# Two graph-attention layers on one core: a second even head per graph turned by DMA transposes, scores of two pairs issued together, a reordered start and end

## The chip, the core and the metric

The kernel runs on one core of one Trainium2 chip. The time is the device time of one execution in microseconds (us); the number that counts is the median over runs. TensorE is called PE in the rows, its weight loads PEld, VectorE DVE, ScalarE ACT, GpSimd POOL, SyncE (which here issues every DMA) SP.

## What is computed

32 graphs of 256 nodes with 256 features pass through two attention layers, each followed by a residual addition and a layer norm. Layer 0 also normalises its input first (gamma, beta) and always lets a node see itself. Cut to what matters:

```python
h = layernorm(x) * gamma + beta                        # layer 0 only
q, k, v = heads(h @ Wqkv)                              # 8 heads of 64 in layer 0, 4 in layer 1
s = where(adj, q @ k.T * 64 ** -0.5, -1e9)             # 256 x 256 per head
x = layernorm(x + (softmax(s) @ v) @ Wout + b)
```

All products are made in fp16 pairs: every fp32 operand is split into a high part and a low part (what the high part leaves), and a product is three fp16 matmuls, high by high, high by low, low by high.

## The kernel before

Every engine has a program written out by hand, with semaphores between them. The work is staged graph by graph. `over_graphs` runs iterations j = -3 to 66: layer 0 is graphs 0 to 31, layer 1 graphs 32 to 63 (the same 32 inputs again, kept in `mid`). The first 7 iterations and those around the change of layer are written out (peeled); the rest of each layer is a hardware loop of two iterations per pass. In iteration j each engine does attention for graph j, pair of heads by pair of heads (4 pairs in layer 0, 2 in layer 1), and beside it "works" of neighbouring graphs: the projections of graph j+1 (QK of each pair, V), the output product OUT of graph j-2. The plans of the layers place a work at a slot; `works(it, slot)` on TensorE, `high_parts` on ScalarE and `low_parts` on VectorE follow them.

One pair of heads goes this way. `scores` on TensorE writes the two heads' 256 x 256 scores into `score_ps[p % 2]` (two PSUM banks, so pairs p and p+2 share them). `mask_pair` on VectorE adds the mask that GpSimd made (`masks`) and takes the row maximum. `exponentials` on ScalarE writes `prob` (fp32). The probabilities must then be turned, since softmax(s) @ v needs them with keys on the partitions:
- the odd head of a pair is split while still unturned: `odd_high` on ScalarE, `odd_low` on VectorE or, for the pairs in `POOL_ODD`, on GpSimd; then SP issues one DMA transpose (`transpose_odd`) into `oddT`;
- the even head is turned by four fp32 transposes on TensorE (`transpose_even`) into the one PSUM bank `probT_ps`, which `even_high` (ScalarE) and `even_low` (VectorE) split; the pairs in `MOVED` instead go the way of the odd head (`moved_high` on ScalarE, `moved_low` on VectorE, `transpose_even` on SP, into `evenT`). Before, MOVED has pair 3 of layer 0 alone.

`values` on TensorE multiplies with v (48 small matmuls a pair, two heads), `invert_sums` and `normalise_pair` on VectorE divide by the row sums, `split_attention` (ScalarE, GpSimd) and `transpose_attention` (SP) prepare OUT, `residual`, `finish_statistics` and `finish_output` end the graph. The values of a pair come two pairs after its scores.

The order around the change is the one of the calls in the five functions `iteration`. In layer 0, per half iteration (p = 0 or 2), TensorE issues scores(p), values(p-2), works(2p), scores(p+1), the transposes of the even head of p, works(2p+1), works(2p+2), values(p-1), works(2p+3). Each engine works its list strictly in order. Two projections may be in PSUM (`work_ps`): work n waits until work n-2 has been read.

At the start SP loads x of graphs 0 and 1, gamma, beta, then all query and key weights of layer 0 (four transfers of 256 KB), and so on; TensorE runs 30 fp32 transposes of a unit matrix (`warm_up`), turns the first input and runs 8 more. The weights are staged in `mid` and split by ScalarE and VectorE (`split_weights`, by the table `split_after`). At the end, the last pair's odd head takes the DMA way like all others, and `turn_last` turns the last attention output on TensorE.

## Time and profile before

| | |
|---|---|
| runs before | 948.09, 948.5, 949.95 us; median 948.5 us |
| profiled execution | 949.48 us, of which the span from first to last instruction is 947.8 us |
| busy share of the span | PE 96%, PEld 76%, DVE 92%, ACT 88%, POOL 76% |
| DMA | 125.53 MB, its queue's packets 67.5% of the 16 engines' time |
| mean granted TensorE clock | 0.986 of full |

A window shows each engine's busy time in a stretch. Busy time of PE counts each matmul from its start to its modelled end, and these overlap, so 100% busy means no gap longer than a matmul's own tail; what the engine can do is read from the distance between starts.

### The profile page before, as it was taken

The numbers are of one execution on the slowest core, as the hardware profiler recorded it, in microseconds if no ns is written. First come the engines' busy times: TensorE is split into PE (matmuls) and PEld (weight loads), VectorE is DVE, ScalarE is ACT, GpSimd is POOL, SyncE is SP. The second block draws the span as 40 slices with busy tenths as digits, with TensorE's granted clock in tenths as the row PEclk, the third lists the DMA queues.
The fourth block names the chain that finished last, engine by engine and source line by source line (L and its number), as shares of the span: only waits on it lengthen the run. The fifth ranks groups of instructions, "written<-read, shape, count | busy, mean of one in ns | idle before, by whom it ended". The sixth has DMA issues, their size and how long they took to land. (4 is left out here: it accounts for less than half of the span.)

```text
span 947.8 us, 36994 instructions
## 1 busy us (share of the span) xinstructions
PE 907.7 (96%) x11822; PEld 717.8 (76%) x11822; DVE 869.2 (92%) x2963; ACT 835.9 (88%) x1800; POOL 720.5 (76%) x871
## 2 busy tenths in 40 slices
PE   7889999999999999999999999989999999999985
PEld 5567777777777777777777778778888888888863
DVE  4899999999999999999999999989999999999984
ACT  4788989998999899899989999888899999999973
POOL 4467777887777787778778776687788888888853
PEclk8999999999999999999999999999999999999996
DMA  7378776666666666666666676768767676767763
GB/s 200 76 126 130 127 128 134 127 132 130 134 127 136 130 133 125 135 133 130 133 130 133 125 135 125 116 124 121 145 139 151 139 151 143 148 144 146 150 122 84
DMA packets 443382, 125.53 MB, mean 132 GB/s; under 512 B 422080, under 2 KB 443072, under 8 KB 443328
## 3 DMA queue, kind: packets, MB, share of 16 engines
q1 hardware_dynamic: 443328, 124.84, 67.5%
q8 instruction: 30, 0.49, 0.2%
q14 instruction: 24, 0.20, 0.1%
HBM read 16.25 MB, written 8.39 MB: 26 GB/s over the span
## 5 line engine op out<-in xcount | busy, mean ns | idle before, releaser
L883 ACT ACTIVATE prob<-score_ps,low_max 128x256 f32<-128x256 f32 x768 | 312.9, 477 | 42.5 <-DVE low_max L1143 41.5
L1143 DVE CUSTOM_DVE_ANT_0 score_ps<-score_ps,mask 128x256 f32<-128x256 f32 x768 | 302.7, 457 | 19.1 <-issue 9.5
L1227 PE MATMUL work_ps<-hT,w_hi 128*128 128x256 f16 x1536 | 261.2, 274 | 4.8 <-DMA hT<-h_split 2.8
L1227 PE MATMUL work_ps<-hT,w_lo 128*128 128x256 f16 x768 | 210.5, 274 | 0.0
L690 POOL TENSOR_TENSOR attn_split<-attn,attn_split 128x512 f16<-128x512 f32 x95 | 114.4, 1204 | 70.0 <-ACT attn_split L839 69.3
L706 POOL TENSOR_TENSOR prob_split<-prob,prob_split 128x512 f16<-128x512 f32 x96 | 111.7, 1164 | 73.2 <-ACT prob_split L867 73.2
L1227 PEld LDWEIGHTS work_ps<-hT,w_hi 128*128 128x128 f16 x1536 | 143.3, 98 | 23.3 <-DVE y L1021 2.3
L1227 PE MATMUL work_ps<-wo_hi,attnT 128*128 128x256 f16 x768 | 138.6, 276 | 0.3 <-DVE qk_lo L1004 0.2
L1004 DVE SCALAR_TENSOR_TENSOR qk_lo<-work_ps,qk_hi 128x512 f16<-128x512 f32 x192 | 130.8, 681 | 8.3 <-ACT qk_hi L793 8.3
L1227 PE MATMUL work_ps<-w_hi,hT 128*128 128x512 f16 (+1 forms) x512 | 133.8, 326 | 0.0
L793 ACT ACTIVATE qk_hi<-work_ps 128x512 f16<-128x512 f32 x192 | 115.4, 602 | 10.6 <-PE work_ps L1227 10.2
L867 ACT ACTIVATE prob_split<-prob 128x512 f16<-128x512 f32 x192 | 122.2, 637 | 2.1
L717 POOL TENSOR_SCALAR mask<-adj_in 128x512 f32<-128x512 uint8 x64 | 123.3, 1926 | 0.0
L858 ACT ACTIVATE probT_hi<-probT_ps 128x512 f16<-128x512 f32 x160 | 95.2, 595 | 28.0 <-PE probT_ps L1322 26.8
L1322 PE MATMUL probT_ps<-ident,prob 128*128 128x128 f32 x640 | 105.1, 287 | 11.9 <-ACT prob L883 7.2
L1121 DVE TENSOR_TENSOR probT_lo<-probT_ps,probT_hi 128x512 f16<-128x512 f32 x160 | 109.4, 684 | 1.8 <-ACT probT_hi L858 1.8
L1143 DVE DVE_READ_ACCUMULATOR2_ANT low_max<- 128x1 f32 x768 | 109.8, 143 | 0.0
L1307 PE MATMUL score_ps<-qk_hi 64*128 64x256 f16 x768 | 106.6, 274 | 0.0
L1227 PE MATMUL work_ps<-wo_lo,attnT 128*128 128x256 f16 x384 | 105.8, 276 | 0.0
L1307 PE MATMUL score_ps<-qk_lo,qk_hi 64*128 64x256 f16 x768 | 104.6, 269 | 0.0
L1307 PE MATMUL score_ps<-qk_hi,qk_lo 64*128 64x256 f16 x768 | 104.6, 269 | 0.0
L1322 PEld LDWEIGHTS probT_ps<-ident,prob 128*128 128x128 f32 x640 | 67.5, 141 | 46.6 <-issue 38.9
(89 smaller groups left out, 2541.4 us busy)
## 6 DMA issues: line engine op xcount, KB each, us to landing
mid<-in_x SPq DMA_DIRECT2D x32, 256.0 KB, 2.8
out<-y_out SPq DMA_DIRECT2D x32, 256.0 KB, 2.4
adj_in<-in_adj SPq DMA_DIRECT2D x64, 64.0 KB, 2.1
oddT<-prob_split SPq DMA_TRANSPOSE x192, 3.1
attnT<-attn_split SPq DMA_TRANSPOSE x95, 3.2
mid<-in_wqkv SPq DMA_DIRECT2D x4, 256.0 KB, 6.2
hT<-h_split SPq DMA_TRANSPOSE x63, 3.1
mid<-in_wqkv SPq DMA_DIRECT2D x1, 512.0 KB, 7.8
```

The costliest lines, as they stand in the source:

```text
L690: nc.gpsimd.tensor_tensor(attn_split[b][:, :, 1, :], attn[b][:, :, :], attn_split[b][:, :, 0, :], ALU.subtract).then_inc(attn_lo_done, 1)
L706: nc.gpsimd.tensor_tensor(prob_split[p % 2][:, 1], prob[p % 2][1][:, :, :], prob_split[p % 2][:, 0], ALU.subtract).then_inc(odd_lo_done[p ...
L717: nc.gpsimd.tensor_scalar(mask[g.par][:, :, :], adj_in[g.par][:, :, :], BIG, BIG, ALU.mult, ALU.subtract).then_inc(mask_raw if g.layer is ...
L793: e = nc.scalar.activation(qk_hi[:, qk_place(g, c.index), :], ps[:, :], ACT.Copy, scale=1 / WSCALE)
L867: nc.scalar.activation(prob_split[p % 2][:, 0], prob[p % 2][1][:, :, :], ACT.Copy).then_inc(odd_hi_done, 1)
L883: e = nc.scalar.activation(prob[p % 2][b][:, qt, :], score_ps[p % 2][b][:, qt * NODES:(qt + 1) * NODES], ACT.Exp, bias=low_max[:, p % 2, b ...
L1004: e = nc.vector.scalar_tensor_tensor(out=qk_lo[:, qk_place(g, c.index), :], in0=ps[:, :], scalar=1 / WSCALE, in1=qk_hi[:, qk_place(g, c.in ...
L1121: nc.vector.tensor_tensor(probT_lo[p % 2][:, :, :], in_two(probT_ps), probT_hi[p % 2][:, :, :], ALU.subtract).then_inc(probT_lo_done, 1)
L1143: e = nc.vector.tensor_tensor_reduce(sc, sc, mask[g.par][:, qt, :], -SCALE, BIG, ALU.add, ALU.min, low_max[:, p % 2, b, qt:qt + 1])
L1227: m = nc.tensor.matmul(dst, a, b, start=n == 0, stop=n == len(mms) - 1)
L1307: m = nc.tensor.matmul(score_ps[p % 2][b][:, qt * NODES:(qt + 1) * NODES], q[rows, at, qt * P:(qt + 1) * P], k[rows, at, NODES:], start=n ...
L1322: m = nc.tensor.transpose(probT_ps[:, at:at + P], prob[p % 2][0][:, qt, kt * P:(kt + 1) * P], ident[:, :])
```

## The change

The changed kernel computes the same. It does five things.

1. `MOVED` of layer 0 becomes pairs 1 and 3: the even head of pair 1 is no longer turned by TensorE (four transposes per graph fewer, 32 graphs) but split unturned and turned by one more DMA transpose per graph. ScalarE makes its high half (`moved_high` in place of `even_high`), GpSimd its low half (`POOL_MOVED`, a new `moved_low` there) in place of VectorE's `even_low`.
2. In layer 0, TensorE issues scores(p) and scores(p+1) one behind the other; VectorE masks both with one low part between them. In layer 1, only the transposes of the graph before stand between the two pairs' scores. All five lists are reordered to suit: GpSimd's `add_bias` and `masks` come earlier in layer 0 and later in layer 1; on VectorE `normalise_pair` follows `invert_sums` at once for pairs 0 and 2; SP's transposes of the attention output move behind or ahead of the odd head's.
3. Start: the query and key weights of pair 0 are loaded first (four transfers of 64 KB), then x of graph 1, then the other pairs' (four of 192 KB); the weight pieces are split elsewhere in the first iterations (`split_after`); the input's statistics for graph 1 come after h_in of graph 0. On ScalarE the high part of pair 1's weights now stands ahead of the first input's.
4. `warm_up` runs 30 and later 4 ordinary fp16 matmuls 128 x 512 on a tile of ones in place of 30 and 8 transposes.
5. End: for the last pair of the last graph the odd head is turned by TensorE as well (`turn_last_odd`), split by ScalarE and VectorE out of PSUM, with no DMA; six matmuls without use follow on TensorE (`keep_busy`).

The diff, cut to its core (left out: the semaphores' declarations, the guards `is_last_pair` in `odd_high`, `odd_low` and SP's `transpose_odd`, the wait for `last_odd_lo` in `values`, and the order of layer 1 on SP, GpSimd, ScalarE and VectorE):

```diff
@@ -50,8 +50,10 @@
-WARM_UP, WARM_AGAIN = 30, 8
-MOVED = ((3,), ())
+KEEP_BUSY = 6
+WARM_UP, WARM_AGAIN = 30, 4
+POOL_MOVED = (1,)
+MOVED = ((1, 3), ())
...
@@ -418,16 +423,16 @@
-        split_after = {(-2, 2): pieces[:2], (-2, 3): pieces[2:V_PIECE], (-1, 1): pieces[V_PIECE:OUT_PIECE],
-           (-1, 3): pieces[OUT_PIECE:OUT_PIECE + 2],
-           **{(j, 3): pieces[OUT_PIECE + 2 + j:OUT_PIECE + 3 + j] for j in range(3)}}
+        split_after = {(FIRST_J, 0): pieces[:1], (-2, 2): pieces[1:2], (-2, 3): pieces[2:V_PIECE],
+           (-1, 1): pieces[V_PIECE:OUT_PIECE], (-1, 2): pieces[OUT_PIECE:OUT_PIECE + 1],
+           **{(j, 3): pieces[OUT_PIECE + 1 + j:OUT_PIECE + 2 + j] for j in range(PEEL)}}
...
@@ -577,51 +591,57 @@
     if it.layer is LAYER0:
         for p in (0, 2):
             if p == 2:
+                transpose_attention(last, 1)
+            transpose_odd(Graph(it, 0), p)
+            if p == 2:
                 transpose_input(Graph(it, 2))
             if p == 0:
                 if not it.fixed or it.j >= -1:
                     load_input(Graph(it, 3))
-            transpose_odd(Graph(it, 0), p)
+                transpose_attention(last, 0)
+                transpose_even(Graph(it, 0), p + 1)
+            transpose_odd(Graph(it, 0), p + 1)
             if p == 2:
-                transpose_attention(last, 1)
                 transpose_even(Graph(it, 0), p + 1)
             if p == 0:
-                transpose_attention(last, 0)
                 load_adjacency(Graph(it, 2))
-            transpose_odd(Graph(it, 0), p + 1)
...
 for tile, row in ((gamma_b, gamma), (beta_b, beta)):
     sp.dma_start(tile[:, :], row.partition_broadcast(P)).then_inc(affine_loaded, DMA)
-for k in range(2):
-    rows = wqkv0[:, k * LAYER0.inner:(k + 1) * LAYER0.inner]
-    for e in range(ET):
-        sp.dma_start(of_role(stage0, LAYER0, k)[:, e],
-                     rows[e * P:(e + 1) * P].rearrange("p (r n) -> p r n", n=P)).then_inc(
-                         qk_weights_loaded, DMA)
+load_queries_keys(0, P, first_weights_loaded)
+load_input(Graph(iteration_of(0), 1))
+load_queries_keys(P, LAYER0.inner, qk_weights_loaded)
...
@@ -700,11 +721,20 @@
+def moved_low(g, p):
+
+    if not g.live or p not in POOL_MOVED:
+        return
+    k = g.which(p)
+    pool.wait_ge(even_hi_done[k], g.n + 1)
+    nc.gpsimd.tensor_tensor(even_split[k][:, 1], prob[p % 2][0][:, :, :], even_split[k][:, 0],
+                            ALU.subtract).then_inc(even_lo_done[k], 1)
...
@@ -751,27 +781,28 @@
     if it.layer is LAYER0:
         input_statistics(after_next)
         split_attention(last, 0)
+        add_bias(last)
+        masks(it)
+        odd_low(Graph(it, 0), 1)
+        moved_low(Graph(it, 0), 1)
+        split_attention(last, 1)
         if after_next.live and after_next.layer is LAYER0:
             affine(after_next)
-        odd_low(Graph(it, 0), 1)
         finish_statistics(finished_graph(it))
         split_input(after_next)
-        split_attention(last, 1)
-        masks(it)
         odd_low(Graph(it, 0), 3)
-        add_bias(last)
...
@@ -856,10 +887,16 @@
+    if is_last_pair(g, p):
+        act.wait_ge(last_odd_turned, 1)
+        act.wait_ge(values_done, g.pair(p) - 1)
+        act.sem_inc(act_passed, 1)
+        nc.scalar.activation(oddT[p % 2][:, 0], turned_odd(), ACT.Copy).then_inc(last_odd_hi, 1)
...
@@ -931,47 +968,51 @@
     if it.layer is LAYER0:
         for p in (0, 2):
-            high_parts(it, 2 * p - 1)
             if p == 2:
-                split_input(Graph(it, 2))
-            even_high(*pairs_back(it, p + 1, 2))
+                split_attention(last, 1)
+            if p == 0:
+                split_attention(last, 0)
             exponentials(Graph(it, 0), p, 0)
             exponentials(Graph(it, 0), p, 1)
             high_parts(it, 2 * p)
+            split_weights(it, p)
             odd_high(Graph(it, 0), p)
-            if p == 2:
-                split_attention(last, 1)
-                finish_output(finished_graph(it), (0,))
-            if p == 0:
-                split_attention(last, 0)
-            split_weights(it, p)
-            if p == 0:
-                norm_input(Graph(it, 2))
             even_high(Graph(it, 0), p)
             high_parts(it, 2 * p + 1)
             exponentials(Graph(it, 0), p + 1, 0)
+            if p == 2:
+                split_input(Graph(it, 2))
+            exponentials(Graph(it, 0), p + 1, 1)
+            even_high(Graph(it, 0), p + 1)
             high_parts(it, 2 * p + 2)
             split_weights(it, p + 1)
+            odd_high(Graph(it, 0), p + 1)
             if p == 2:
                 moved_high(Graph(it, 0), p + 1)
+            if p == 0:
+                moved_high(Graph(it, 0), p + 1)
+            high_parts(it, 2 * p + 3)
+            if p == 0:
+                norm_input(Graph(it, 2))
+            if p == 2:
+                finish_output(finished_graph(it), (0,))
                 finish_output(finished_graph(it), (1,))
-            exponentials(Graph(it, 0), p + 1, 1)
-            odd_high(Graph(it, 0), p + 1)
...
@@ -1174,44 +1224,45 @@
         for p in (0, 2):
             mask_pair(Graph(it, 0), p)
-            even_low(*pairs_back(it, p + 1, 2))
+            low_parts(it, 2 * p - 1)
+            mask_pair(Graph(it, 0), p + 1)
+            low_parts(it, 2 * p)
+            split_weights(it, p)
             invert_sums(*pairs_back(it, p, 2))
-            low_parts(it, 2 * p - 1)
             normalise_pair(*pairs_back(it, p, 2))
-            low_parts(it, 2 * p)
+            low_parts(it, 2 * p + 1)
             odd_low(Graph(it, 0), p)
-            mask_pair(Graph(it, 0), p + 1)
-            low_parts(it, 2 * p + 1)
+            if p == (0 if it.fixed and it.j == FIRST_J else 2):
+                input_statistics(Graph(it, 3))
+            even_low(Graph(it, 0), p)
             odd_low(Graph(it, 0), p + 1)
-            even_low(Graph(it, 0), p)
+            even_low(Graph(it, 0), p + 1)
             invert_sums(*pairs_back(it, p + 1, 2))
             low_parts(it, 2 * p + 2)
             normalise_pair(*pairs_back(it, p + 1, 2))
+            output_statistics(it, 2 * p + 2)
             if p == 2:
                 moved_low(Graph(it, 0), p + 1)
-            output_statistics(it, 2 * p + 2)
-            if p == (0 if it.fixed and it.j == FIRST_J else 2):
-                input_statistics(Graph(it, 3))
-            split_weights(it, p)
             split_weights(it, p + 1)
...
@@ -1322,6 +1373,23 @@
+    if is_last_pair(g, p):
+        turn_last_odd(g, p)
+
+def turn_last_odd(g, p):
+
+    pe.wait_ge(probs, g.head(2 * p) + 2)
+    for qt in range(NT):
+        for kt in range(NT):
+            m = nc.tensor.transpose(turned_odd()[:, qt, kt, :], prob[p % 2][1][:, qt, kt * P:(kt + 1) * P],
+                                    ident[:, :])
+    m.then_inc(last_odd_turned, 1)
+    keep_busy(KEEP_BUSY)
+
+def keep_busy(count):
+
+    for _ in range(count):
+        nc.tensor.matmul(score_ps[1][1][:, :], qk_hi[:, 0, 0:P], qk_hi[:, 0, :], start=True, stop=True)
 def values(g, p):
...
@@ -1375,11 +1446,11 @@
             scores(Graph(it, 0), p)
-            transpose_even(*pairs_back(it, p + 1, 2))
+            scores(Graph(it, 0), p + 1)
+            works(it, 2 * p)
             values(*pairs_back(it, p, 2))
-            works(it, 2 * p)
-            scores(Graph(it, 0), p + 1)
             transpose_even(Graph(it, 0), p)
+            transpose_even(Graph(it, 0), p + 1)
             works(it, 2 * p + 1)
             works(it, 2 * p + 2)
             values(*pairs_back(it, p + 1, 2))
@@ -1387,11 +1458,12 @@
         scores(Graph(it, 0), p)
-        transpose_even(*pairs_back(it, p + 1, 2))
+        if Graph(it, -1).layer is LAYER1:
+            transpose_even(*pairs_back(it, p + 1, 2))
+        scores(Graph(it, 0), p + 1)
         values(*pairs_back(it, p, 2))
         works(it, 2 * p)
         works(it, 2 * p + 1)
-        scores(Graph(it, 0), p + 1)
         transpose_even(Graph(it, 0), p)
         values(*pairs_back(it, p + 1, 2))
         works(it, 2 * p + 2)
...
@@ -1400,7 +1472,7 @@
     for _ in range(count):
-        nc.tensor.transpose(value_ps[:, 0:P], ident[:, :], ident[:, :])
+        nc.tensor.matmul(score_ps[1][1][:, :], qk_hi[:, 0, 0:P], qk_hi[:, 0, :], start=True, stop=True)
```

How the order moves on TensorE: the head of layer 0's loop. `score_ps` are the scores of a pair (six rows a pair), `work_ps` a work, `probT_ps` the transposes, `value_ps` the values. Before, from the end of the V projection to the start of OUT:

```order
L1227 MATMUL work_ps<-w_hi,hT 128x512
L1298 REGISTER_ALU
L1307 MATMUL score_ps<-qk_hi 128x256 x2
L1307 MATMUL score_ps<-qk_lo,qk_hi 128x256 x2
L1307 MATMUL score_ps<-qk_hi,qk_lo 128x256 x2
L1307 MATMUL score_ps<-qk_hi 128x256 x2
L1307 MATMUL score_ps<-qk_lo,qk_hi 128x256 x2
L1307 MATMUL score_ps<-qk_hi,qk_lo 128x256 x2
L1316 REGISTER_ALU
L1318 REGISTER_ALU
L1322 MATMUL probT_ps<-ident,prob 128x128 x4
```

Now, from the end of pair 0's scores to the V projection:

```order
L1358 MATMUL score_ps<-qk_hi,qk_lo 128x256 x2
L1349 REGISTER_ALU
L1358 MATMUL score_ps<-qk_hi 128x256 x2
L1358 MATMUL score_ps<-qk_lo,qk_hi 128x256 x2
L1358 MATMUL score_ps<-qk_hi,qk_lo 128x256 x2
L1358 MATMUL score_ps<-qk_hi 128x256 x2
L1358 MATMUL score_ps<-qk_lo,qk_hi 128x256 x2
L1358 MATMUL score_ps<-qk_hi,qk_lo 128x256 x2
L1325 REGISTER_ALU
L1278 MATMUL work_ps<-w_hi,hT 128x512
```

Scores follow scores twice a graph where a work stood between them, and transposes follow values, no longer scores.

GpSimd in layer 0's loop (`prob_split` is an odd head's low half, `even_split` the moved head's). Before, from the input's split to the bias:

```order
L681 TENSOR_TENSOR h_split<-h_in,h_split 128x2x2x128
L689 REGISTER_ALU
L690 TENSOR_TENSOR attn_split<-attn,attn_split 128x2x256
L713 ISA
L715 REGISTER_ALU
L717 TENSOR_SCALAR mask<-adj_in 128x512
L723 AFFINE_SELECT mask<-mask 128x512
L705 REGISTER_ALU
L706 TENSOR_TENSOR prob_split<-prob,prob_split 128x512
```

Now, from the first attention split on:

```order
L711 TENSOR_TENSOR attn_split<-attn,attn_split 128x2x256
L773 ISA
L776 ISA
L776 TENSOR_TENSOR x_res<-mid,bias 128x512
L743 ISA
L745 REGISTER_ALU
L747 TENSOR_SCALAR mask<-adj_in 128x512
L753 AFFINE_SELECT mask<-mask 128x512
L726 ISA
L727 TENSOR_TENSOR prob_split<-prob,prob_split 128x512
L735 REGISTER_ALU
L736 TENSOR_TENSOR even_split<-prob,even_split 128x512
```

Bias and mask now stand ahead of pair 1's odd head, and the new low half right behind it.

## Rows read from the trace of the kernel before

**Rows 1.** Windows: stretch, us, busy PE, PEld, DVE, ACT, POOL, clock, DMA share, GB/s

```profile
438.57:549.64 111.07, 109.84 (x1442) 85.15 (x1441) 105.11 (x369) 103.02 (x222) 87.67 (x109) 1.00 0.66 131
697.64:782.81 85.17, 85.17 (x1156) 70.63 (x1154) 83.05 (x281) 78.70 (x173) 71.04 (x82) 1.00 0.70 146
567.82:604.34 36.52, 36.52 (x482) 28.41 (x480) 33.91 (x119) 33.84 (x73) 25.55 (x32) 1.00 0.72 121
```

**Rows 2.** Timeline of POOL: the bias of three graphs running (start us, us)

```profile
438.57 1.27 POOL L746 TENSOR_TENSOR x_res<-mid,bias 128x512 f32<-128x512 f32 x1
457.35 1.27 POOL L746 TENSOR_TENSOR x_res<-mid,bias 128x512 f32<-128x512 f32 x1
475.60 1.27 POOL L746 TENSOR_TENSOR x_res<-mid,bias 128x512 f32<-128x512 f32 x1
```

**Rows 3.** Timeline of PE: a pair's scores between two works (start us, us)

```profile
577.61 0.27 PE L1227 MATMUL work_ps<-hT,w_lo 128*128 128x256 f16 x1
577.81 0.28 PE L1307 MATMUL score_ps<-qk_hi 64*128 64x256 f16 x2
...
578.37 0.27 PE L1307 MATMUL score_ps<-qk_hi,qk_lo 64*128 64x256 f16 x2
578.57 0.66 PE L1322 MATMUL probT_ps<-ident,prob 128*128 128x128 f32 x4
579.06 0.38 PE L1227 MATMUL work_ps<-hT,w_hi 128*128 128x256 f16 x2
```

**Rows 4.** Groups by line: the halves of a moved and of an unmoved head

```profile
L1121 DVE TENSOR_TENSOR probT_lo<-probT_ps,probT_hi 128x512 f16<-128x512 f32 x160 | 109.4, 684 | 1.8 <-ACT probT_hi L858 1.8
L858 ACT ACTIVATE probT_hi<-probT_ps 128x512 f16<-128x512 f32 x160 | 95.2, 595 | 28.0 <-PE probT_ps L1322 26.8
L849 ACT ACTIVATE even_split<-prob 128x512 f16<-128x512 f32 x32 | 19.9, 622 | 0.0
L706 POOL TENSOR_TENSOR prob_split<-prob,prob_split 128x512 f16<-128x512 f32 x96 | 111.7, 1164 | 73.2 <-ACT prob_split L867 73.2
```

**Rows 5.** Waits, whole span (us in total, times, longest us)

```profile
POOL prob_split L706 <- ACT prob_split L867: 73.2, 66, 6.5
POOL attn_split L690 <- ACT attn_split L839: 69.3, 67, 2.6
PE value_ps L1352 <- DMA oddT<-prob_split: 5.0, 6, 1.2
```

**Rows 6.** Timelines of DVE and POOL near 25 us; line L1129 (ns min/median/max)

```profile
24.68 1.19 DVE L1104 SCALAR_TENSOR_TENSOR wo_lo<-mid,wo_hi 128x1024 f16<-128x1024 f32 x1
24.85 1.08 POOL L649 TENSOR_TENSOR x_stats_vpe<-x_stats_mv,eps_t 128x2 f32<-128x2 f32 x1 [1.31 <-DVE x_stats_mv L996]
L1129 DVE TENSOR_TENSOR prob_split<-prob,prob_split x96: 681/682/1229, 30.0 to 927.6; 128x512 f16<-128x512 f32 x96
L649 POOL TENSOR_TENSOR x_stats_vpe<-x_stats_mv,eps_t x33: 191/197/1079, 4.8 to 942.7; 128x2 f32<-128x2 f32 x33
```

**Rows 7.** The start: timelines of PE and DVE, and a window (columns as rows 1)

```profile
1.89 5.98 PE L1403 MATMUL value_ps<-ident 128*128 128x128 f32 x30 [1.89 <-POOL v_hi L643]
13.64 0.61 PE L1227 MATMUL work_ps<-hT,w_hi 128*128 128x256 f16 x2 [0.73 <-DVE w_lo L1104]
26.39 0.43 DVE L1143 CUSTOM_DVE_ANT_0 score_ps<-score_ps,mask 128x256 f32<-128x256 f32 x1
10.00:15.00 5.00, 4.03 (x19) 3.26 (x20) 3.14 (x8) 3.37 (x7) 1.28 (x4) 0.54 1.04 323
```

**Rows 8.** The end: timelines of ACT, SP and PE

```profile
926.91 0.63 ACT L867 ACTIVATE prob_split<-prob 128x512 f16<-128x512 f32 x1
929.12 2.19 SPq L537 DMA_TRANSPOSE oddT<-prob_split  x1
933.45 0.21 PE L1352 MATMUL value_ps<-v_hi,probT_hi 128*128 128x65 f16 x1 [2.09 <-issue]
938.28 0.42 PE L1227 MATMUL work_ps<-wo_lo,attnT 128*128 128x256 f16 x1
```

93 lines of the change are left out of this document (60 added, 33 removed).

## The prediction, made blind

> **What bounds the kernel now.** I read the windows first, then the pace of the graphs, then TensorE's timeline, then groups and waits. In six graphs of layer 0, 111.07 us, TensorE is busy 109.84 us, VectorE 105.11, ScalarE 103.02, GpSimd 87.67; in nine graphs of layer 1, 85.17 us, TensorE is busy all the time [rows 1]. So a graph takes 111.07/6 = 18.51 us in layer 0 and 9.46 in layer 1. The bias of three graphs running stands 18.78 and 18.25 us apart [rows 2]: the first step holds the loop's branch, the second doesn't, and the two peeled graphs take 36.52/2 = 18.26 us each [rows 1]. 18.26 us without a gap on TensorE is what TensorE's own list costs; the loop adds 0.26 us a graph on the mean. TensorE is the bound in both layers. VectorE has 18.51 - 17.52 = 1.0 us a graph to spare in layer 0, ScalarE 1.3, GpSimd 3.9.
>
> What TensorE's list is made of shows around one pair's scores [rows 3]. The last matmul of the work before starts at 577.61 and holds the engine 0.11 us (the spacing within the scores is 0.11 too: six rows in five steps from 577.81 to 578.37), so the scores start 0.09 us after it could; the last of them ends at 578.48 and the transposes start at 578.57, again 0.09 us later. The four transposes take 0.49 us to the next start (579.06). The same holds at each of the four pairs of a graph.
>
> **The change, part by part.**
>
> *One even head less on TensorE.* 0.49 us a graph. ScalarE's high half changes from 595 to 622 ns, VectorE loses 684 ns, GpSimd gains a subtraction like its present one, 1164 ns [rows 4]. SP issues one more DMA transpose a graph.
>
> *Scores side by side.* Two exits and two entries a graph go: 4 x 0.09 = 0.36 us. The transposes now follow values instead of scores; no row shows that step. Between no gap and the 0.09 us that they have now, I take none, since the gap stands ahead of scores and behind them alike, so it seems to belong to them and not to what follows. That bound is worth 2 x 0.09 a graph, 5.8 us in all.
>
> TensorE's list comes to 18.26 - 0.49 - 0.36 = 17.41 us. Beside it stand VectorE with 17.52 - 0.68 = 16.84 us (96.7%), ScalarE with 17.17 + 0.03 = 17.20 (98.8%) and GpSimd with 14.61 + 1.16 = 15.77 (90.6%). The nearest row of an engine that full beside a TensorE without gaps is VectorE in layer 1, 83.05/85.17 = 97.5% [rows 1]. If ScalarE gets no fuller than that, the period is 17.20/0.975 = 17.64 us. I take the middle of 17.41 and 17.64, 17.53: 0.73 us a graph, times 32, **23.4 us**. Ends: TensorE's full gain, 0.85 x 32 = 27 us; and nothing, if ScalarE stays at today's 92.7% (17.20/0.927 = 18.55 us, above today's period).
>
> *GpSimd's longer list.* It runs in order and now waits 3.9 us a graph, nearly all of it for ScalarE's high halves [rows 5]. Its new list has 17.41 - 15.77 = 1.6 us to spare, so 2.3 us of waiting must vanish. Bias and mask, which wait for nothing recent, now stand where it would wait for pair 1's odd head, so they can fill that. I cost it at nothing; the cover is ScalarE running less far behind.
>
> *The port.* One small GpSimd operation took 1.08 us instead of its usual 0.2 while VectorE ran a subtraction with both operands in SBUF, 24.68 to 25.87 us; but VectorE's 96 subtractions of that kind have a median of 682 ns at a minimum of 681, with one of at most 1229 [rows 6]. So GpSimd may wait for VectorE, and VectorE hardly ever for GpSimd. I take nothing for the 32 new operations.
> The Trainium skill ("SBUF — State Buffer", section "SBUF: two separate sides") says that a VectorE operation with two SBUF inputs and a GpSimd operation that reads SBUF take one shared port pair as an exclusive lock: whoever starts first blocks the other for its whole length. The trace agrees for GpSimd waiting; what it would cost if VectorE were blocked as often is a rival below.
>
> *The new DMA transpose.* The queue is at 66% in layer 0 [rows 1]; nine transposes a graph where eight were, in a shorter period, come to at most 0.66 x 9/8 x 18.51/17.53 = 78%. The transfers of pair 1 feed its values half an iteration later. TensorE waited for odd heads 5.0 us in the whole run, six times [rows 5]. Zero, with 5 us as the upper end.
>
> *Layer 1.* The same instructions on TensorE, in another order; it has no gap to win there. VectorE's slack is 0.24 us a graph; an order that makes it wait as much again costs up to 0.24 x 32 = 8 us. Since each wait there has about half an iteration of cover, I take zero.
>
> *The start.* The first projection starts at 13.64 us with the granted clock at 0.54 in that window, the low level, after 6 us of transposes that had not raised it; the first mask operation comes at 26.39 [rows 7], behind a weight split of 1.19 us [rows 6] and another. The bytes ahead of the last query weights are the same, and ScalarE now takes pair 1's weights ahead of the first input, so the first projection starts no earlier. But if the wide matmuls raise the clock, one and a half projections of 12 matmuls, now at twice 0.11 us each, run at 0.11 (2 us), and the splits ahead of the mask go elsewhere. I take **3 us**. Ends: the 30 wide matmuls take, at four times 0.11 or twice 0.11 us each, 6.6 to 13 us from 1.9 us on, and the input must still be turned between their end and the first projection at 13.6, so up to 2 us lost; and up to 6 won.
> On the clock, the Trainium skill ("TensorE: Matmul & The Clock Gate", section "Part 4: PE-mode transpose") says that transposes do not count as activity for the clock gate; the trace agrees as far as it goes, and by that rule the new warm-up does raise it.
>
> *The end.* ScalarE's split of the last odd head starts at 926.91, its transfer is issued at 929.12, the values start at 933.45 [rows 8]. Turned on TensorE it needs 0.49 + 0.60 + 0.68 us behind probabilities that are ready at 926.9 [rows 3, 4], after other work in the queues: about 931.3, 2.1 us earlier. The last products run at the low level (a matmul's tail of 0.42 us at 938.28 [rows 8], 0.27 elsewhere [rows 3]), some 13 of 24 by my estimate, at 0.11 us more, 1.4 us, which the six useless matmuls may save. **3.5 us**, between 1 and 5.
>
> Sum: 23.4 + 3 + 3.5 = 29.9 us. The profiled execution took 949.5 us (span 947.8), so it would be 919.6; it was 1.0 us above the median of the runs, hence a forecast of **919 us** for the median.
>
> **The rivals.**
> - *ScalarE's list decides.* For: it would be at 98.8%, and with both scores written together its exponentials come in two bursts, while it waits for transposes issued later on TensorE. Against: it falls behind only where TensorE leads. Half of layer 0's gain remains: 0.36 x 32 + 6.5 = 18 us, 930 us; 927 to 940.
> - *All of it arrives.* 27 + 5 + 5 = 37 us: 911. For: layer 1 shows TensorE without a gap beside 97.5%. Against: three engines above 96% at once show in no row.
> - *GpSimd becomes the bound, slower.* Should its 3.9 us of waits stay, a graph takes 15.77 + 3.90 = 19.67 us, 1.16 more than today: +37 - 6.5, 979 us. It decides from 1.6 us of remaining waits a graph on; equal times from 2.5. Against: the list was reordered just there.
> - *The lock.* If each new GpSimd operation held VectorE for its 1.16 us, VectorE would need 18.00 us, at 97.5% a period of 18.46: +6.4 us in layer 0, -6.5 elsewhere: 948, no change. The medians speak against it [rows 6]. This is the Trainium skill's rule on the port, taken at full.
> - *A moved head that doesn't pay* (its transfer or its low half arrives late and TensorE waits as long as it won), 0.49 x 32 = 16 us given back: 935.
>
> **How the numbers follow.** Forecast (911 to 926) 52%, all of it (below 911) 10%, ScalarE or a late moved head (926 to 940) 28%, the lock or another return to today's time 4%, GpSimd 6%. A tenth lies beyond each end of 909 to 936, about. A measurement can tell about 0.2%, 1.9 us, from no change: faster 0.90, same 0.04, slower 0.06.
>
> **What would show it.** Steps of 17.4 to 17.6 us between biases where no branch lies (18.25 today); scores of two pairs 0.11 us apart on TensorE; transposes after values without the 0.09 us; ScalarE above 97%; GpSimd's waits for ScalarE at half; no wait of values for `evenT`; a granted clock of 1.00 in the window from 10 to 15 us if the warm-up works; values of the last pair less than 5 us after the last exponential. Wrong, if the step is above 18 us, or if layer 1's 9.46 moves by over 0.1.

## The result and the profile after

The changed kernel takes 936.62 us (median of 8 runs, 934.67 to 943.13) beside 948.3 us before (median of 8 as well): ratio 0.9888, 95% interval [0.9868, 0.9909]. Five more runs, made together with later experiments, gave 935.11 us, ratio 0.9861 [0.9836, 0.9886]. So it is faster, by 11 to 13 us where 29.5 were forecast; the median lies 0.6 us above the range of 909 to 936. Its eight spans go from 933.0 to 941.4 us, with a mean granted clock of 0.994 to 0.987: the long ones are those in which TensorE stood at the low level longer. The profiled execution (943.06 us, span 941.3) is one of the long ones, so a second profiled execution stands beside it (s4_again, span 931.6).

By stage, from the starts of each graph's first score matmul on TensorE's timeline (us):

| | before | changed | changed, again |
|---|---|---|---|
| start to graph 0's scores | 23.60 | 22.00 | 21.55 |
| graph 0 to 6 | 116.41 | 116.86 | 113.98 |
| graph 6 to 28 (22 graphs, looped) | 407.27 | 396.63 | 396.05 |
| graph 28 to 32 (written out) | 71.02 | 73.55 | 73.07 |
| graph 32 to 60 (layer 1) | 269.98 | 272.17 | 271.35 |
| graph 60 to 63 | 31.06 | 28.33 | 28.34 |
| graph 63 to the end | 28.42 | 31.80 | 27.29 |

Windows of the changed kernel, as [rows 1]: six graphs of layer 0 (12 to 18), nine of layer 1 (38 to 47).

```profile
246.64:354.62 107.98, 106.10 (x1418) 83.46 (x1418) 103.77 (x360) 100.81 (x222) 96.86 (x114) 1.00 0.76 149
671.05:757.05 86.00, 85.47 (x1154) 70.59 (x1154) 81.79 (x279) 77.16 (x171) 70.83 (x82) 1.00 0.68 143
```

A graph takes 107.98/6 = 18.00 us in layer 0 and 9.56 in layer 1. Per graph of layer 0 VectorE is busy 17.30 us (16.84 forecast; 0.27 of the difference is one subtraction, `even_split` of pair 3, that takes 0.95 us on the mean where it took 0.68), ScalarE 16.80 (17.20), GpSimd 16.14 (15.77). None is at the 97.5% that the prediction took for full, and TensorE isn't without gaps either: nobody is full. GpSimd's biases, as [rows 2]:

```profile
395.23 1.28 POOL L776 TENSOR_TENSOR x_res<-mid,bias 128x512 f32<-128x512 f32 x1
413.23 1.27 POOL L776 TENSOR_TENSOR x_res<-mid,bias 128x512 f32<-128x512 f32 x1
431.25 1.27 POOL L776 TENSOR_TENSOR x_res<-mid,bias 128x512 f32<-128x512 f32 x1
```

TensorE's timeline, as [rows 3], through one half of a graph:

```profile
399.70 0.27 PE L1278 MATMUL work_ps<-hT,w_lo 128*128 128x256 f16 x1
399.91 0.28 PE L1358 MATMUL score_ps<-qk_hi 64*128 64x256 f16 x2
...
400.47 0.27 PE L1358 MATMUL score_ps<-qk_hi,qk_lo 64*128 64x256 f16 x2
400.58 0.27 PE L1358 MATMUL score_ps<-qk_hi 64*128 64x256 f16 x2
...
401.12 0.27 PE L1358 MATMUL score_ps<-qk_hi,qk_lo 64*128 64x256 f16 x2
401.33 0.39 PE L1278 MATMUL work_ps<-hT,w_hi 128*128 128x256 f16 x2
...
403.35 0.19 PE L1426 MATMUL value_ps<-v_hi,oddT 128*128 128x65 f16 x1
403.38 0.63 PE L1373 MATMUL probT_ps<-ident,prob 128*128 128x128 f32 x4
403.84 0.38 PE L1278 MATMUL work_ps<-hT,w_hi 128*128 128x256 f16 x2
...
406.48 0.27 PE L1278 MATMUL work_ps<-hT,w_lo 128*128 128x256 f16 x1
407.14 0.20 PE L1423 MATMUL value_ps<-v_hi,evenT 128*128 128x65 f16 x1 [0.39 <-DMA oddT<-prob_split]
```

The second pair's scores follow the first's at 0.11 us (400.47, 400.58), and the transposes follow values after 0.03 us: the list got shorter as forecast. But at 407.14 TensorE stands 0.55 us (0.66 between the starts, 0.11 of them the matmul's) until an odd head has landed. I summed over graphs 13 to 28 what the starts are apart beyond each matmul's own width and the 0.09 us around scores: 0.70 us a graph, of them 0.44 ahead of values, 0.14 ahead of the transposes and 0.12 ahead of work 6; before, the sum was 0.22. The list itself (what is left of the step when these waits are taken out) is 18.04 - 0.70 = 17.34 us, for which 17.41 was forecast. **What the forecast of the loop lacks is waiting, not work.** The waits of the whole run, as [rows 5]:

```profile
POOL prob_split L727 <- ACT prob_split L904: 63.9, 68, 4.2
ACT qk_hi L824 <- PE work_ps L1278: 47.4, 94, 2.2
POOL attn_split L711 <- ACT attn_split L870: 33.4, 32, 2.5
PE value_ps L1423 <- DMA oddT<-prob_split: 12.1, 18, 2.7
```

### The profile page after: what moved, and what is told of

Read it like the earlier page. It is cut to its first block and busy times, and to the rows that moved or that the text cites. A ratio compares the mean times of both kernels' runs of the same rounds, so it can differ in the third digit from the quotient of the medians.

```text
span 941.3 us, 36827 instructions
## 1 busy us (share of the span) xinstructions
PE 893.4 (95%) x11700; PEld 706.8 (75%) x11700; DVE 864.8 (92%) x2931; ACT 823.6 (87%) x1800; POOL 769.4 (82%) x904
## 5 line engine op out<-in xcount | busy, mean ns | idle before, releaser
L920 ACT ACTIVATE prob<-score_ps,low_max 128x256 f32<-128x256 f32 x768 | 308.3, 485 | 14.0 <-DVE low_max L1193 12.5
L1278 PEld LDWEIGHTS work_ps<-hT,w_hi 128*128 128x128 f16 x1536 | 141.4, 98 | 32.1 <-issue 9.5
L727 POOL TENSOR_TENSOR prob_split<-prob,prob_split 128x512 f16<-128x512 f32 x96 | 111.2, 1158 | 63.9 <-ACT prob_split L904 63.9
L711 POOL TENSOR_TENSOR attn_split<-attn,attn_split 128x512 f16<-128x512 f32 x95 | 110.3, 1161 | 36.1 <-ACT attn_split L870 33.4
L1193 DVE DVE_READ_ACCUMULATOR2_ANT low_max<- 128x1 f32 x768 | 106.1, 138 | 0.0
L889 ACT ACTIVATE probT_hi<-probT_ps 128x512 f16<-128x512 f32 x128 | 77.9, 608 | 23.3 <-PE probT_ps L1373 23.2
L1278 PEld LDWEIGHTS work_ps<-wo_hi,attnT 128*128 128x128 f16 x768 | 76.0, 99 | 20.3 <-issue 5.8
L1426 PE MATMUL value_ps<-v_hi,oddT 128*128 128x65 f16 x768 | 90.4, 194 | 0.0
L1423 PE MATMUL value_ps<-v_hi,oddT 128*128 128x65 f16 x768 | 90.4, 195 | 0.0
```

The lines of the kernel that those rows point to most:

```text
L711: nc.gpsimd.tensor_tensor(attn_split[b][:, :, 1, :], attn[b][:, :, :], attn_split[b][:, :, 0, :], ALU.subtract).then_inc(attn_lo_done, 1)
L727: nc.gpsimd.tensor_tensor(prob_split[p % 2][:, 1], prob[p % 2][1][:, :, :], prob_split[p % 2][:, 0], ALU.subtract).then_inc(odd_lo_done[p ...
L920: e = nc.scalar.activation(prob[p % 2][b][:, qt, :], score_ps[p % 2][b][:, qt * NODES:(qt + 1) * NODES], ACT.Exp, bias=low_max[:, p % 2, b ...
L1193: e = nc.vector.tensor_tensor_reduce(sc, sc, mask[g.par][:, qt, :], -SCALE, BIG, ALU.add, ALU.min, low_max[:, p % 2, b, qt:qt + 1])
L1278: m = nc.tensor.matmul(dst, a, b, start=n == 0, stop=n == len(mms) - 1)
L1423: nc.tensor.matmul(dst, p_hi, v_head(ly, v_hi[g.par], kt, h, VW), start=kt == 0, stop=False)
```

## The experiments

A step is the time from one graph's first scores to the next graph's. Steps are read from the profiled execution: layer 0 as the mean over graphs 13 to 28, layer 1 over 36 to 60; "first" is the start of the first scores. The steps repeat within about 0.03 us, while medians of equal kernels move by 1.5 us and more, so a step decides where it can. The other columns repeat less well: four profiles with the changed kernel's code in graphs 28 to 32 (changed, s4_again, r3_end, r4_warm) take 73.1 to 75.1 us there. Ratios are to the kernel before, run beside each, with 95% intervals.

| kernel | first | layer 0 | 28 to 32 | layer 1 | 63 to end | median us | ratio |
|---|---|---|---|---|---|---|---|
| before | 23.60 | 18.49 | 71.0 | 9.47 | 28.5 | 948.3 | 1 |
| changed | 22.00 | 18.04 | 73.6 | 9.59 | 31.8 | 936.6 | 0.9888 [0.9868, 0.9909] |
| s4_again | 21.55 | 18.01 | 73.1 | 9.56 | 27.3 | 935.1 | 0.9861 [0.9836, 0.9886] |
| q1_queue | 21.64 | 17.97 | 74.1 | 9.59 | 27.8 | 935.7 | 0.9872 [0.9854, 0.9891] |
| q2_layer1 | 21.13 | 18.02 | 76.2 | 9.48 | 26.5 | 933.6 | 0.9852 [0.9828, 0.9877] |
| q3_hint | 22.02 | 18.03 | 78.8 | 9.55 | 29.6 | 945.6 | 0.9968 [0.9952, 0.9984] |
| q4_head1 | 21.79 | 18.48 | 77.9 | 9.62 | 28.2 | 952.2 | 1.0038 [1.0022, 1.0055] |
| r1_invert | 21.75 | 17.96 | 74.7 | 9.60 | 28.8 | 933.7 | 0.9836 [0.9813, 0.9859] |
| r2_pool3 | 20.89 | 18.09 | 73.9 | 9.56 | 28.3 | 935.8 | 0.9869 [0.9845, 0.9893] |
| r3_end | 22.07 | 18.03 | 74.6 | 9.56 | 29.2 | 932.2 | 0.9820 [0.9799, 0.9841] |
| r4_warm | 21.78 | 18.04 | 75.1 | 9.58 | 29.0 | 938.2 | 0.9884 [0.9863, 0.9904] |
| s1_xstats | 21.42 | 17.95 | 75.5 | 9.56 | 28.6 | 933.5 | 0.9837 [0.9810, 0.9865] |
| s2_ystats | 22.51 | 17.96 | 75.1 | 9.60 | 29.0 | 935.1 | 0.9858 [0.9831, 0.9885] |
| s3_three | 22.26 | 17.95 | 74.8 | 9.48 | 25.4 | 932.1 | 0.9817 [0.9791, 0.9843] |
| t1_mask | 22.09 | 17.85 | 76.1 | 9.57 | 28.9 | 941.4 | 0.9912 [0.9888, 0.9937] |
| t2_noodd3 | 22.31 | 17.81 | 72.7 | 9.56 | 29.5 | 930.1 | 0.9798 [0.9769, 0.9827] |
| t3_four | 22.63 | 17.87 | 74.6 | 9.48 | 26.8 | 934.9 | 0.9836 [0.9813, 0.9859] |
| t4_both | 22.50 | 17.82 | 73.9 | 9.59 | 28.3 | 933.3 | 0.9814 [0.9787, 0.9841] |
| u1_finish | 20.95 | 17.87 | 73.7 | 9.56 | 29.3 | 928.9 | 0.9785 [0.9765, 0.9805] |
| u2_all | 21.40 | 18.00 | 74.3 | 9.49 | 25.7 | 932.6 | 0.9820 [0.9796, 0.9844] |

**Is it the transfers?** q1_queue changes SP's order in layer 0.

```diff
+    transpose_attention(last, p // 2)
     transpose_odd(Graph(it, 0), p)
...
+    transpose_odd(Graph(it, 0), p + 1)
+    transpose_even(Graph(it, 0), p + 1)
```

> The changed kernel, with SP's order in the first half of a layer-0 iteration changed: the attention output's transpose goes ahead of pair 0's odd head (which is ready 3 us later), and pair 1's odd head ahead of its moved even head. Theory A (head-of-line waiting on SP): pair 1's two transposes are issued 1.4 us earlier, TensorE's waits of values for oddT (0.3 to 0.8 us in nearly every graph) vanish, a layer-0 graph takes 17.65 instead of 18.03 us, the run 8 to 11 us less than the changed kernel: 926 to 929 us. Theory B (VectorE or ScalarE sets the pace and the transfer's wait only hides that): the wait moves to another place of TensorE's list, the step stays within 0.1 us of 18.03, the run within 2 us of 936.6.

Theory A fell. TensorE's waits for odd heads went from 12.1 to 0.7 us, but its waits for exponentials ahead of the transposes grew from 3.6 to 10.1 us:

```profile
PE probT_ps L1369 <- ACT prob L916: 10.1, 25, 1.5
PE value_ps L1419 <- DMA oddT<-prob_split: 0.7, 1, 0.7
```

The step stayed at 17.97: the transfer's wait lay on top of another that ends as late. One thing did go: in layer 0 the alternation of 17.7 and 18.35 us between one graph and the next became 17.92 and 18.01. In layer 1 it stayed (9.47 and 9.64).

**Is that alternation the loop's branch?** q3_hint gives the loops a prefetch hint.

```diff
-        with eng.Fori((layer.first + PEEL) // 2, (last - PEEL) // 2) as i:
+        with eng.bass.Fori((layer.first + PEEL) // 2, (last - PEEL) // 2, engines=[eng.engine],
+                           hint_back_edge=True) as i:
```

> The changed kernel with a prefetch hint for the branch that closes each loop. Steps between graphs alternate 17.7 and 18.35 us in layer 0, 9.47 and 9.64 in layer 1. If the longer step is the branch's fetch of instructions on an engine close to full, both become 17.7 and 9.47: 12 x 0.6 + 12 x 0.17 = 9 us less, 928 us. If the branch costs the same with the hint, or the longer step comes from waits with a period of two graphs, no change: 935 to 938.

No step moved (18.03, 9.55, alternating as in the changed kernel), but graphs 28 to 32, where the loop is left, took 5 us more, and graphs 60 to 63, behind layer 1's loop, 31.1 us instead of 28.3. The run is 9 us slower than the changed kernel by the medians, 7.6 by the ratios. With q1_queue this says that in layer 0 the alternation came from waits that repeat every two graphs; what makes it in layer 1 is open.

**What are the change's two parts worth?** q4_head1 puts pair 1's even head back on TensorE and leaves the scores side by side.

```diff
-POOL_MOVED = (1,)
-MOVED = ((1, 3), ())
+POOL_MOVED = ()
+MOVED = ((3,), ())
...
                         works(it, 2 * p + 3)
+                        transpose_even(Graph(it, 0), p + 1)
```

> The changed kernel with pair 1's even head back on TensorE (four transposes a graph more; high half by ScalarE, low half by VectorE, no new transfer, no low half on GpSimd); the scores still side by side. TensorE's list grows by 0.49 us a graph. Theory A (the moved head's transfer delays pair 1's values by about as much as it saves): values' waits for oddT vanish and the graph takes 17.9 to 18.1 us, run 934 to 938. Theory B (the moved head pays in full): 18.5 us a graph, run 950 to 953. VectorE gains 0.68 us a graph, to 17.5 of 18: if it sets the pace, 18.3 and more, run 943 or more.

Theory B: the step is 18.48, so the moved head pays 0.44 us of its 0.49. What is left of the change in layer 0, **the scores side by side with the reordering that goes with them, pays nothing** beside 18.49 before. TensorE loses here what the order saves it, in q4_head1:

```profile
392.54 0.27 PE L1277 MATMUL work_ps<-hT,w_lo 128*128 128x256 f16 x1
393.35 0.39 PE L1277 MATMUL work_ps<-hT,w_hi 128*128 128x256 f16 x2 [0.54 <-DVE qk_lo L1043]
```

Two pairs' masks now stand in one burst on VectorE, and the low half that frees `work_ps` stands behind them; in every graph TensorE waits 0.70 us for it (all its waits before: 0.22). That the burst is the reason is read from the order; the burst alone wasn't taken out.

**Is it an engine's load?** Three experiments on q1_queue. r1_invert takes VectorE's reciprocal away from the operation that needs it; r2_pool3 gives pair 3's low half to GpSimd.

```diff
+                        invert_sums(*pairs_back(it, p, 2))
                         low_parts(it, 2 * p)
                         split_weights(it, p)
-                        invert_sums(*pairs_back(it, p, 2))
```

> q1_queue with VectorE's reciprocal of pairs 0 and 2 moved one operation ahead (a low half now stands between it and the normalisation that needs it). Theory B, made precise: in layer 0 VectorE has no slack left; in q1_queue the operations start 17.84 us apart in sum, of a period of 17.96, and the normalisation starts 0.20 us after the reciprocal where 0.09 would do without the dependence. Twice 0.11 us a graph then comes out of the period: 17.75 us, 5 to 6 us of the run, about 930. If VectorE isn't the bound (theory C: the chain from TensorE's values through DVE and back sets it, in which the reciprocal now waits for values), no change within 0.05 us a graph, or slower.

```diff
-POOL_MOVED = (1,)
+POOL_MOVED = (1, 3)
...
                     odd_low(Graph(it, 0), 3)
+                    moved_low(Graph(it, 0), 3)
```

> q1_queue with the low half of pair 3's moved head on GpSimd too (it stood on VectorE, where it holds the engine 0.82 us in place of 0.60 while GpSimd subtracts as well). VectorE loses 0.82 us a graph. If VectorE is the bound, TensorE's list of 17.40 us (17.02 + 0.38 of gaps around scores) comes next and a graph takes 17.45 to 17.6 us: 9 to 12 us less than q1_queue, 924 to 927. GpSimd's busy time grows from 90% to about 97 of 100: if it can't keep that beside its waits, 18 us or more: 936 or slower. The new subtraction ends about 0.5 us later than VectorE's did, so values of pair 3 may wait for evenT by up to 1 us in the written-out graphs.

Neither moved the step down (17.96, 18.09): theory B, that VectorE's full list sets the pace, isn't right either. In r2_pool3 GpSimd is 95.5% busy over these graphs, so a gain on VectorE could be lost there. Then two equal savings in two places of VectorE's list:

```diff
-                partial_statistics(x_norm, mid_of(g))
+                partial_statistics(x_norm, mid_of(g)[:, :, 0:64])
```

> q1_queue with the statistics of layer 0's input taken over 64 of 256 columns (the computation is changed so): two VectorE operations a graph of 0.33 us become about 0.13, 0.4 us a graph less. They stand between VectorE's last low half of queries and keys and the first mask of the next graph. Theory D (a cycle through four engines sets 17.96 us: TensorE's transposes of pair 0 wait for the exponential, that for the mask, the mask for VectorE's list behind the last low half, that for TensorE's projection, which stands behind the transposes): this piece of VectorE lies on the cycle, so the graph takes about 17.6 us and TensorE's waits ahead of the transposes (0.49 us a graph) go. If no cycle of that kind sets the pace: 17.96 as before.

```diff
-                partial_statistics(output_norm(g)[0], y[g.par])
+                partial_statistics(output_norm(g)[0], y[g.par][:, :, 0:64] if g.layer is LAYER0 else y[g.par])
```

> The control to s1_xstats: q1_queue with the statistics of layer 0's output taken over 64 of 256 columns (the computation is changed so): the same 0.4 us a graph less on VectorE, but between the masks of pair 1 and of pair 2, where no wait of TensorE ends. Theory D: at most the 0.11 us a graph for which work 6 waits on VectorE, so 17.9 to 17.96. If VectorE's total load were what counts (theory B), the same 17.6 as s1_xstats.

Both steps stayed (17.95, 17.96), so theory D as I put it fell too. But s1_xstats showed where the saving went. In q1_queue, GpSimd's subtraction of pair 3's odd head, VectorE's of the moved head, and the next mask:

```profile
385.26 1.16 POOL L723 TENSOR_TENSOR prob_split<-prob,prob_split 128x512 f16<-128x512 f32 x1 [0.30 <-ACT prob_split L900]
386.07 0.90 DVE L1155 TENSOR_TENSOR even_split<-prob,even_split 128x512 f16<-128x512 f32 x1
386.89 0.42 DVE L1189 CUSTOM_DVE_ANT_0 score_ps<-score_ps,mask 128x256 f32<-128x256 f32 x1
```

and the same three in s1_xstats:

```profile
387.84 1.16 POOL L723 TENSOR_TENSOR prob_split<-prob,prob_split 128x512 f16<-128x512 f32 x1 [0.30 <-ACT prob_split L900]
388.31 1.23 DVE L1155 TENSOR_TENSOR even_split<-prob,even_split 128x512 f16<-128x512 f32 x1
389.47 0.42 DVE L1189 CUSTOM_DVE_ANT_0 score_ps<-score_ps,mask 128x256 f32<-128x256 f32 x1
```

VectorE starts 0.81 us after GpSimd in the one and 0.47 in the other, and ends 0.55 and 0.54 us after GpSimd's end in both. It is held until GpSimd has done, and a gain ahead of it becomes a longer subtraction.

**Is the held subtraction on the cycle?** t1_mask puts VectorE's subtraction behind the next mask; t2_noodd3 leaves GpSimd's out.

```diff
                         mask_pair(Graph(it, 0), p)
+                        if p == 0:
+                            moved_low(Graph(it, -1), 3)
                         low_parts(it, 2 * p - 1)
```

> q1_queue with VectorE's low half of pair 3's moved head put behind the first mask of the next graph. Theory E: a layer-0 graph takes 17.96 us because GpSimd's subtraction of pair 3's odd head holds VectorE's subtraction (it takes 0.90 us here and 1.23 in s1_xstats, always ending 0.55 us after GpSimd's, where 0.68 is usual), and the next mask, the exponential and TensorE's transposes stand behind it. Then the masks start 0.6 to 0.9 us earlier, TensorE's wait ahead of the transposes (0.49 us a graph) goes, and a graph takes 17.5 to 17.7 us: 5 to 9 us less than q1_queue, 927 to 931; evenT of pair 3 leaves 1.6 us later, which may cost up to 1 us in each of the eight written-out graphs. If the lock isn't on the cycle, the step stays 17.96.

```diff
                 pool.wait_ge(odd_hi_done, g.pair(p) + 1)
+                if g.layer is LAYER0 and p == 3:
+                    nc.gpsimd.tensor_tensor(spare[:, :], eps_t[:, :], minus_half[:, :],
+                                            ALU.add).then_inc(odd_lo_done[p % 2], 1)
+                    return
```

> q1_queue with GpSimd's low half of pair 3's odd head left out (a subtraction of 128 x 2 stands in its place, so the values use a low half that is not this head's): nothing holds VectorE's subtraction of the moved head there. Theory E: that subtraction takes 0.68 us instead of 0.90, the mask comes 0.2 us earlier and the step falls by at least 0.2 us to 17.75 or less, down to 17.5. If GpSimd isn't on the cycle: 17.96.

In t2_noodd3 every one of the 32 subtractions takes 0.68 to 0.69 us, and the mask follows after 0.60:

```profile
383.56 0.68 DVE L1159 TENSOR_TENSOR even_split<-prob,even_split 128x512 f16<-128x512 f32 x1
384.16 0.42 DVE L1193 CUSTOM_DVE_ANT_0 score_ps<-score_ps,mask 128x256 f32<-128x256 f32 x1
```

The step fell to 17.81 and the run to 930.1. So theory E is right in kind and too large in size: the hold costs 0.16 us a graph, 5.6 us of the run by the medians (GpSimd is relieved of 1.16 us a graph in it too, so this is an upper bound). t1_mask gained 0.12 a graph in the loop, but cost more outside it (941.4): in the graphs ahead of the loop and behind it TensorE waited 11.0 us for `evenT`, which now leaves later, instead of 5.1 in q1_queue, and 4.6 for a low half of V, instead of none. The next two ask what binds at 17.8: t4_both is t1_mask with s1_xstats's cut; u1_finish is t2_noodd3 with two operations of ScalarE moved.

> t1_mask with s1_xstats's shorter input statistics (0.4 us a graph less on VectorE; computation changed so). In s1_xstats the saving vanished into the longer subtraction (1.23 us). Without the lock it should count if VectorE's list binds next: 0.1 to 0.3 us a graph below t1_mask. If TensorE's list (17.4 us) binds already in t1_mask, no difference.

```diff
                             moved_high(Graph(it, 0), p + 1)
+                            finish_output(Graph(it, -3), (0,))
+                            finish_output(Graph(it, -3), (1,))
...
-                        if p == 2:
-                            finish_output(finished_graph(it), (0,))
-                            finish_output(finished_graph(it), (1,))
```

> t2_noodd3 (GpSimd's low half of pair 3's odd head left out, so that nothing holds VectorE) with ScalarE's two operations that end a layer-0 graph (0.49 us each) moved from the end of the iteration to the first half of the next, where ScalarE waits 0.66 us for TensorE anyway. Theory F: with the lock away the step of 17.81 us is set by a cycle through ScalarE: TensorE's transposes of pair 0 to its work 5 (10.7 us), and from there 11 operations of ScalarE without a gap to the exponential of the next graph's pair 0 (6.9 us), on which the transposes wait 0.23 us a graph. Taking 0.98 us out of that stretch makes TensorE's waits ahead of the transposes vanish; what stays is its list of 17.4 us and the 0.11 us ahead of work 6: 17.5 to 17.6 us, the run 5 to 7 us less than t2_noodd3: 923 to 925. If the step stays at 17.8, the cycle is another one (VectorE's list).

17.82 and 17.87: neither went down. ScalarE ahead of the exponential that TensorE's transposes wait for, first in t2_noodd3, then in u1_finish:

```profile
402.30 0.66 ACT L870 ACTIVATE attn_split<-attn 128x512 f16<-128x512 f32 x1
402.84 1.32 ACT L920 ACTIVATE prob<-score_ps,low_max 128x256 f32<-128x256 f32 x3
```

```profile
402.00 0.63 ACT L870 ACTIVATE attn_split<-attn 128x512 f16<-128x512 f32 x1
403.38 0.84 ACT L920 ACTIVATE prob<-score_ps,low_max 128x256 f32<-128x256 f32 x2 [0.75 <-DVE low_max L1192]
```

In the first ScalarE has no gap from TensorE's work 5 on; relieved of 0.98 us it waits 0.75 for VectorE's mask instead. In t4_both VectorE is relieved and ScalarE has no gap. The two paths, through ScalarE and through VectorE, are nearly equally long, and a saving on one alone is worth nothing. Both at once I didn't try, so that they are the last bound is argued, not shown.

**Layer 1, start, end.** q2_layer1 has layer 1's order of the kernel before on all five engines (diff as in the change, reversed, with ScalarE's `high_parts(it, 2 * p - 1)` only after layer 1's first graph); r3_end the old end; r4_warm the old warm-up.

> The changed kernel with layer 1's order of the kernel before on all five engines; layer 0, start and end as changed. If layer 1's order cost the 2.7 us between graphs 36 and 60, a layer-1 graph goes back from 9.56 to 9.46 us and the run is 2 to 4 us faster than the changed kernel (933 to 934). If it is instead an effect of something carried over from layer 0 (where the loop's code lies, the state at the change of layer), layer 1 stays at 9.56 and the run at 936 to 937. The waits of the input's transpose in the last graphs (1.4 and 0.7 us before) may come back, so the gain may be as small as 0.

```diff
         def is_last_pair(g, p):
-            return g.is_number(ALL - 1) and p == LAYER1.pairs - 1
+            return False
```

> The changed kernel with the old way at the end: the last odd head split unturned and turned by DMA, no useless matmuls. The prediction put 3.5 us on the new end (1 to 5): 940. In the profiled executions the stretch from graph 63's first scores to the end takes 26.4 to 31.8 us with the new end, 28.5 before. If the new end brings nothing, 936 to 937.

```diff
-WARM_UP, WARM_AGAIN = 30, 4
+WARM_UP, WARM_AGAIN = 30, 8
...
-                    nc.tensor.matmul(score_ps[1][1][:, :], qk_hi[:, 0, 0:P], qk_hi[:, 0, :], start=True, stop=True)
+                    nc.tensor.transpose(value_ps[:, 0:P], ident[:, :], ident[:, :])
```

> The changed kernel with the old warm-up (30 and 8 fp32 transposes). If the 512-column matmuls are what lifts the granted clock in the window from 10 to 20 us (1.00 against 0.54 before), that window falls back to about 0.54, graph 0's first scores come at 23.5 instead of 22.0 us, and the run takes 1 to 2 us more: 938. If the early clock is hidden behind the weights' splits, first scores at 22 and 936 to 937.

q2_layer1 brought the old step back (9.48): layer 1's new order costs 0.11 us a graph, 2.7 us from graph 36 to 60. r3_end was 3 to 4 us faster by median, but its profile doesn't show it at the end (29.2 us from graph 63, within the 26.5 to 31.8 of the kernels with the new end). That profile is the longest of its five runs, at a mean granted clock of 0.988 where the other four have 0.994 to 0.997; the changed kernel's eight have 0.987 to 0.994. So the gain goes with less time at the low level; whether the old end brings that isn't shown. r4_warm's first scores come as early as with the new warm-up. Windows of 10 to 15 us, first the changed kernel, then r4_warm:

```profile
10.00:15.00 5.00, 4.36 (x28) 2.62 (x27) 2.45 (x5) 3.21 (x5) 1.97 (x5) 1.00 1.09 332
```

```profile
10.00:15.00 5.00, 2.22 (x21) 1.82 (x20) 3.10 (x6) 3.42 (x6) 2.06 (x5) 1.00 1.11 337
```

The granted clock is 1.00 in both, 0.54 before [rows 7].

**Combinations.** s3_three is q1_queue, q2_layer1 and r3_end together; t3_four adds t1_mask; u2_all is s3_three with u1_finish's move and, on ScalarE:

```diff
+                        if p == 2:
+                            odd_high(Graph(it, 0), p + 1)
                         high_parts(it, 2 * p + 2)
                         split_weights(it, p + 1)
-                        odd_high(Graph(it, 0), p + 1)
+                        if p == 0:
+                            odd_high(Graph(it, 0), p + 1)
```

> The three edits that helped or did no harm, together on the changed kernel: q1_queue's order of SP, layer 1's order of the kernel before (q2_layer1), the old end (r3_end). If they add up: 936.6 - 0.9 - 3.0 - 4.4 = 928; if the 4.4 of r3_end was spread between runs, 932 to 933.

> s3_three with t1_mask's order of VectorE. If t1's gain of 5 to 9 us holds, 923 to 927; if t1 brings nothing, 932 as s3_three.

> A kernel that computes everything, made from what the experiments say: the changed kernel with q1_queue's order of SP, layer 1's order of the kernel before, the old end, ScalarE's two last operations of a graph moved as in u1_finish, and ScalarE's high half of pair 3's odd head ahead of the last high half of queries and keys (0.48 us earlier, so that GpSimd's subtraction ends before VectorE's begins). Theories E and F: 17.5 to 17.7 us a graph in layer 0, 9.48 in layer 1: 922 to 926. If GpSimd's subtraction still holds VectorE's or the moved operations cost elsewhere: 17.9 and 931 to 933, as s3_three.

> The changed kernel itself once more, beside the others on one chip: 936.6 if the earlier runs stand, within 934 to 938; its profile shows whether the wait of 2.1 us for a transfer near 116 us, the low clock behind it, and the low clock at the end are there in every run. If they are not, graph 60 starts 3 to 6 us earlier than 881 and the span is under 937.

They didn't add up: 932.1, 934.9 and 932.6 us, no better than r3_end alone (932.2). In u2_all VectorE's subtraction is free (0.68 us) yet the step is 18.00, with VectorE without a gap from its last wait to the mask but for one: the high half of the queries and keys comes 0.5 us later, and VectorE's low half of it starts 0.28 us behind the reciprocal instead of 0.09. r3_end, s3_three and u2_all are the fastest of the kernels that compute everything: by ratio 17 us ahead of before and 4 to 7 ahead of the changed one. s4_again shows that the changed kernel's wait of 2.1 us for an odd head's transfer near 116 us, and the low clock behind it, are not in every run; its graph 60 starts at 876.0 instead of 881.2.

## Why the prediction was wrong

- **TensorE's list, 17.41 us: right.** It measures 17.34; both savings are there, and no 0.09 us stands ahead of the transposes.
- **The period, 17.53: wrong, the step that failed.** I set it midway between TensorE's list and the fullest engine's busy time over 0.975, which is 0.12 us of waiting on top of the list, as if each engine met only its own load. Measured are 0.70 us of waits on a list of 17.34. The nearest row for mine, layer 1 before [rows 1], had an order in which the waits were covered. Here waits across engines make the period: the moved head's transfer, issued ahead of the odd head's, delays values (0.44 us; with that cured, q1_queue, the transposes wait 0.49 for an exponential instead); the masks in one burst delay `work_ps` (0.12 us here, 0.70 in q4_head1); the held subtraction delays the next mask. No engine needed to be full. Which chain of waits is the last bound stays open.
- **The loop's branch.** 17.53 is a step without the 0.26 us a graph that I read as the branch's [rows 2]. The sum keeps them without a word, since it subtracts 0.73 us from today's mean: for the loop it forecasts 18.51 - 0.73 = 17.78 us, and 18.01 to 18.04 were measured, a gain of 0.45 to 0.48. In the changed kernel the hint left the steps as they were, and with q1_queue's order of SP two successive steps differ by only 0.08 us. The hint wasn't tried on the kernel before, so that its 0.26 us were the branch's isn't shown.
- **Layer 0 in all, 23.4 us: measured 7.7 and 11.6** (594.70 us from graph 0 to 32 before, 587.04 and 583.10 now). The 22 looped graphs gave 10.6 and 11.2 where 0.73 each would be 16.1; so of the 16 and 12 us that are missing the loop accounts for 5, and the ten written-out graphs for the other 10 and 7. Graphs 28 to 32 lost 2.5 and 2.1 where 2.9 were to be won, graphs 0 to 6 lost 0.5 in one profile and won 2.4 in the other. I had multiplied a looped graph's gain by 32: that is the second thing that failed, and the larger one. In graphs 28 to 32 TensorE hardly waits before (0.4 us in one wait); in the changed kernel it waits 4.7 us for transfers (4.0 in s4_again), one of them 2.7 us long, at the last pairs of layer 0:

```profile
PE value_ps L1423 <- DMA oddT<-prob_split: 2.7, 1, 2.7
PE value_ps L1423 <- DMA evenT<-even_split: 2.0, 3, 0.9
```

  So there the prediction's zero for the new transfer was wrong. In the written-out graphs the moved head also lands later. Transposes into `evenT` in the changed kernel (us to landing last), first 380 to 500 us, then 530 to 600:

```profile
evenT<-even_split SPq DMA_TRANSPOSE x13, 3.3
```

```profile
evenT<-even_split SPq DMA_TRANSPOSE x7, 4.2
```

  Values waited 0.92 and 0.84 us for it at 561 and 580 us; q1_queue lands after 3.2 and 4.7. Why it lands later there wasn't tried.
- **The port lock, taken at zero: mis-sized.** It costs up to 0.16 us a graph and 5.6 us of the run (t2_noodd3 against q1_queue); with the lock avoided in other ways the step didn't fall (18.00 in u2_all, 18.09 in r2_pool3), so its price alone isn't shown. [Rows 6] show VectorE hardly ever held because GpSimd's order kept the two apart; I read as a property of the engines what was one of the order. And it hits not the new subtraction but the old one of pair 3. "Whoever starts first blocks the other for its whole length", as I put the Trainium skill ("SBUF — State Buffer", section "SBUF: two separate sides"), fits: GpSimd's subtraction, which starts first, keeps its 1.16 us, and VectorE's ends 0.55 us after it. The rival built on it had the right mechanism, at 0.27 us of holding a graph (954 ns on the mean instead of 684, one operation a graph) instead of 1.16.
- **The moved head: paid in full,** 18.48 to 18.04, and 952.2 to 936.6 us for the run (ratios 1.0038 and 0.9888). The rival against it is out.
- **ScalarE's list: not the bound,** at 93% (16.80 of 18.00 us), though the result lies in that rival's range of 927 to 940. Right number, other mechanism.
- **GpSimd:** its waits ahead of the attention's low half fell from 69.3 to 33.4 us, ahead of the odd heads' only from 73.2 to 63.9 [rows 5]. It is 90% busy and didn't become the bound.
- **Layer 1, zero: wrong by 0.11 us a graph** (q2_layer1), within the 8 us allowed, but above the 0.1 us that I had named as a sign of being wrong, as the step of layer 0 is above my 18; the written-out graphs 60 to 63 gave 2.7 us back.
- **The start, 3 us: 1.6 to 2.1 at graph 0's scores, through the clock as forecast, but not through the wide matmuls.** The warm-up's kind doesn't matter (r4_warm). My reading that transposes had not raised the clock was wrong. TensorE's transposes early and late in the warm-up, first the kernel before, then r4_warm (start, us to the end of the last, count):

```profile
2.59 3.62 PE L1403 MATMUL value_ps<-ident 128*128 128x128 f32 x16
7.16 0.71 PE L1403 MATMUL value_ps<-ident 128*128 128x128 f32 x5
```

```profile
2.62 4.69 PE L1475 MATMUL value_ps<-ident 128*128 128x128 f32 x21
9.35 1.04 PE L1475 MATMUL value_ps<-ident 128*128 128x128 f32 x8
```

  They start 0.21 us apart at first and 0.11 later, from 7.05 us on before and from 8.3 in r4_warm: the low level, then the high one, with nothing but these fp32 transposes on the engine. The changed kernel's wide matmuls do the same at 8.3 us, 0.43 and then 0.21 us apart. (The clock column shows 1.00 from the start of the span in all of these, so in the first microseconds only the spacing tells the level.) So the sentence of the prediction that the trace agrees with the Trainium skill ("TensorE: Matmul & The Clock Gate", section "Part 4: PE-mode transpose") is wrong; the measurement speaks against that rule here. What kept the first projection slow before is that the clock, once up, fell at 10.4 us, after TensorE had stood 2.4 us waiting for the first input, which now arrives earlier (r4_warm) or finds the engine busy (the changed kernel).
- **The end, 3.5 us: nothing of it is seen.** From graph 63 on the changed kernel took 31.8 and 27.3 us, 28.4 before, 29.2 with the old way. With layer 1's old order the new end takes 26.5 (q2_layer1), the old one 25.4, 26.8 and 25.7 (s3_three, t3_four, u2_all). The values of the last pair start 9.6 and 5.9 us after the last exponential, not the less than 5 that I had named; 6.6 before. TensorE at the end of the changed kernel:

```profile
914.63 0.63 PE L1373 MATMUL probT_ps<-ident,prob 128*128 128x128 f32 x4 [2.08 <-DVE probT_lo L1167]
917.40 0.37 PE L1278 MATMUL work_ps<-wo_hi,attnT 128*128 128x256 f16 x1 [1.41 <-DMA attnT<-attn_split]
919.91 1.06 PE L1373 MATMUL probT_ps<-ident,prob 128*128 128x128 f32 x4
920.76 1.06 PE L1384 MATMUL score_ps<-ident,prob 128*128 128x128 f32 x4
921.62 2.16 PE L1392 MATMUL score_ps<-qk_hi 128*128 128x512 f16 x6
926.50 0.69 PE L1437 MATMUL score_ps<-ident,attn 128*128 128x128 f32 x2 [2.00 <-DVE attn L1217]
```

  In this profile the clock falls at 916.2 us (0.62 in the window from 915 to 920 us), during the wait of 1.41 us for the attention output's transfer: four transposes take twice their 0.43 us (919.91 to 920.76), and the six useless matmuls, 2 us long, stand in the way of the pair before. The level rises at 923.0 us, as they end, and falls again at 926.4, after 2 us of waiting for the attention output, so the raise is gone before the last products. In s4_again the same wait of 2.08 us stands ahead of the last even heads, but the clock stays at 1.00 up to 919.1 us, and the same six matmuls are shorter:

```profile
913.61 1.46 PE L1392 MATMUL score_ps<-qk_hi 128*128 128x512 f16 x6
```

  From the even heads behind that wait to the next values it is 9.0 us in the one profile and 5.5 in the other: 3.5 of the 4.5 us between their ends. In these runs the length of the end goes more with the moment at which the clock falls than with the way the last head is turned.

## What to carry to other kernels

Shortening the busiest engine's list gives the list's gain only where the order keeps every wait covered; the fullest engine's load doesn't give the period. Following the longest way round through all engines is the better question, but here even that found no single cure: each wait that an experiment took away was replaced by another that ended nearly as late. When an operation takes longer than its kind usually does, look at what GpSimd or VectorE, the other of the two, does meanwhile: a saving ahead of a held operation vanishes in its duration, so that the engine looks fuller and not faster. A gain seen in a looped graph is not a gain of the written-out ones; count them apart, and look there for waits on transfers.

## What the runs showed of the hardware

- A VectorE subtraction with both operands in SBUF that starts during a GpSimd subtraction ends 0.54 to 0.55 us after GpSimd's, whether it began 0.47 or 0.81 us into it: 1.23 or 0.90 us in the profile in place of 0.68, while GpSimd's takes its usual 1.16 (q1_queue, s1_xstats).
- The branch hint on both loops left their steps as they were and made the run 8 to 9 us longer, 5 of them in the four graphs behind layer 0's loop and 3 in the three behind layer 1's (q3_hint against the changed kernel).
- TensorE's granted clock rose from the low to the high level while the engine ran fp32 transposes alone: their starts stand 0.21 us apart up to 6.85 us and 0.11 from 7.05 on in the kernel before. It fell to 0.5 at 10.4 us (0.72 in the window from 10 to 11 us), behind an idle stretch from 7.9 to 10.2. In r4_warm it stayed at 1.00 over a longer idle stretch, 10.4 to 13.2 us; what tells the two apart is open.
- A DMA transpose into `evenT` lands 3.3 us after its issue in the looped graphs and 4.2 in the written-out ones from 530 us on (changed kernel, medians); why is open.
